# Projections with rows along the PSUM bank, and a group's values moved by GpSimd

**Profile.** How to read it: one execution, slowest core, us unless ns; L and a number is a source line. 1 busy time by engine, 2 the same in 40 slices (tenths; PEclk the granted TensorE clock), 3 DMA queues, 4 the chain that set the end, 5 groups by cost and what they waited for, 6 DMA issues and landing times.

```text
span 2414.8 us, 36047 instructions
## 1 busy us (share of the span) xinstructions
PE 2254.6 (93%) x12664; PEld 1220.6 (51%) x12664; DVE 1464.6 (61%) x3257; ACT 1183.2 (49%) x2273; POOL 506.3 (21%) x646
## 2 busy tenths in 40 slices
PE   6688898999999999999899999989898999999998
PEld 5455554545455455555555555545443444444443
DVE  6767787857667576787877778777752221221222
ACT  5465677645556465565666666576861101011010
POOL 4433323212312122131312222122220000000000
PEclk8699898999999999999999999999999999999999
DMA  5000324312313123231413133243323000000000
GB/s 179 1 1 19 104 82 164 103 47 72 117 42 114 35 58 120 80 108 53 144 53 112 54 106 116 78 122 98 100 61 97 0 18 0 14 5 5 13 1 18
DMA packets 135122, 163.59 MB, mean 68 GB/s; under 512 B 41616, under 2 KB 96912, under 8 KB 134672
## 3 DMA queue, kind: packets, MB, share of 16 engines
q1 hardware_dynamic: 134944, 161.29, 21.7%
HBM read 94.51 MB, written 53.35 MB: 61 GB/s over the span
## 4 chain that ended last, share of the span: by engine, by line
PE 76%; DMA 6%; DVE 6%; ACT 4%; SPq 3%; issue 2%; POOL 1%; ACTq 0%; POOLq 0%; DVEq 0%
PE ps L1505 15%; PE ps L1443 10%; PE ps L1516 7%; PE ps L1413 7%; PE ps L1397 7%; PE ps L1422 5%; PE ps L1458 5%; PE ps L1367 3%; PE ps L1286 3%; DMA scr_q<-big 3%; PE ps L1372 3%; PE ps L1467 2%; PE ps L1490 2%; PE ps L1378 1%; DVE peaks L2086 1%
## 5 line engine op out<-in xcount | busy, mean ns | idle before, releaser
L2086 DVE TENSOR_REDUCE peaks<-ps 128x4 f32<-128x512 f32 x960 | 625.0, 681 | 220.3 <-PE ps L1367 91.3
L1697 ACT ACTIVATE big<-ps 128x512 f32<-128x512 f32 x960 | 551.5, 603 | 362.7 <-PE ps L1397 252.9
L1901 POOL TENSOR_SCALAR_AFFINE_SELECT big<-big 128x512 f32<-128x512 f32 x384 | 248.3, 660 | 1010.6 <-ACT big L1697 1010.2
L1505 PE MATMUL ps<-xt,big 128*128 128x512 f32 x896 | 390.1, 593 | 2.8 <-issue 2.8
L1397 PE MATMUL ps<-big 99*128 99x512 bf16 (+3 forms) x1536 | 347.5, 305 | 23.5 <-ACT big L1697 18.2
L1443 PE MATMUL ps<-big,xt 128*128 128x512 f32 (+1 forms) x768 | 295.7, 497 | 0.5 <-DVE peaks L2086 0.2
L1505 PEld LDWEIGHTS ps<-xt,big 128*128 128x128 f32 x896 | 168.8, 190 | 209.3 <-issue 208.2
L1413 PE MATMUL ps<-big,vs 128*32 128x512 f32 (+3 forms) x3072 | 247.7, 450 | 11.5 <-POOL big L1901 8.2
L1786 ACT ACTIVATE t<-ps 128x512 f32<-128x512 f32 x56 | 33.5, 598 | 457.6 <-PE ps L1505 457.6
L1686 ACT ACTIVATE ps<-cbf 128x512 f32<-128x512 bf16 x384 | 230.8, 605 | 37.3 <-DVE peaks L2086 31.5
L2142 DVE SCALAR_TENSOR_TENSOR t<-rest,t 128x512 f32<-128x512 f32 x56 | 38.7, 691 | 280.4 <-PE ps L1505 276.8
(11 more groups left out here) (225 smaller groups left out, 2906.2 us busy)
## 6 DMA issues: line engine op xcount, KB each, us to landing
big<-scr_q SPq DMA_DIRECT2D x96, 384.0 KB, 4.1
scr_q<-big SPq DMA_DIRECT2D x48, 384.0 KB, 2.9
scr_q<-big SPq DMA_DIRECT2D x48, 256.0 KB, 3.1
recb<-scr_sums SPq DMA_DIRECT2D x96, 128.0 KB
big<-scr_k SPq DMA_DIRECT2D x48, 192.0 KB, 3.3
big<-in_ffn_gu SPq DMA_DIRECT2D x14, 512.0 KB, 6.2
scr_q<-big SPq DMA_DIRECT2D x48, 128.0 KB, 3.2
ctxt<-ots SPq DMA_DIRECT2D x192, 32.0 KB
```

What stands on the lines that cost most here:

```text
L1505: mm = pe.matmul(bank_of(kind, n, m), wgu[:, m // 2, c, way, m % 2 * P:(m % 2 + 1) * P], xt[:, c, :], start=(c == 0), stop=(c == DC - 1))
L1697: act.activation(probs[:, i * S:(i + 1) * S], bank_of("exp", g, i), ACT.Exp, scale=1.0 / 16 if attn_of(n) == 1 else 0.25).then_inc(made["p ...
L1901: pool.affine_select(block_, block_, [[0, GQ], [1, P]], ALU.is_ge, zero, base=0, channel_multiplier=-1).then_inc(made["cut"], 1)
L2086: dve.tensor_reduce(to, blocks, AX.X, ALU.max, negate=True).then_inc(made["negmax"], 1)
```

**Old kernel.**

- time, median of 3: 2406.73 us (2395.95 to 2408.65)
- profiled execution: its time, its span: 2416.49 us, 2414.8 us
- TensorE busy: 2254.6 us, 93%
- VectorE busy: 1464.6 us, 61%
- ScalarE busy: 1183.2 us, 49%
- GpSimd busy: 506.3 us, 21%
- mean granted TensorE clock: 0.963
- chain that ended last: PE 76%, DMA 6%, DVE 6%, ACT 4%, SPq 3%, issue 2%, POOL 1%

**Reference program.**

```python
def _rope(x, theta_base):
    b, h, s, d = x.shape
    inv_freq = 1.0 / theta_base ** (jnp.arange(0, d, 2, dtype=jnp.float32)[:d // 2] / d)
    freqs = jnp.arange(s, dtype=jnp.float32)[:, None] * inv_freq[None, :]
    cos = jnp.cos(freqs).astype(x.dtype)
    sin = jnp.sin(freqs).astype(x.dtype)
    x1, x2 = (x[..., :d // 2], x[..., d // 2:])
    return jnp.concatenate([x1 * cos - x2 * sin, x2 * cos + x1 * sin], axis=-1)
q = (x @ Wq).reshape(b, s, NHQ, HEAD_DIM).transpose(0, 2, 1, 3)
k = (x @ Wk).reshape(b, s, NHKV, HEAD_DIM).transpose(0, 2, 1, 3)
v = (x @ Wv).reshape(b, s, NHKV, HEAD_DIM).transpose(0, 2, 1, 3)
q = _rope(q, THETA)
k = _rope(k, THETA)
qg = q.reshape(b, NHKV, q_per_kv, s, HEAD_DIM)
scores = jnp.einsum('bkgqd,bkmd->bkgqm', qg, k) / np.sqrt(HEAD_DIM)
scores = jnp.where(causal, scores, -jnp.inf)
attn = jax.nn.softmax(scores, axis=-1)
out = jnp.einsum('bkgqm,bkmd->bkgqd', attn, v)
out = out.reshape(b, NHQ, s, HEAD_DIM).transpose(0, 2, 1, 3).reshape(b, s, HIDDEN)
return out @ Wo
```

**Patch.** The query and key projections swap their operands, so that channels lie on the partitions and rows of x along the bank; the values alone keep rows on the partitions, in one bank. The five transposes of the rotated chunks of an iteration go. Rope becomes, chunk by chunk, a swapped copy of the two halves by ScalarE, one multiplication with the cosines, one with the signed sines and an addition by VectorE; the tables of cosines and sines are transposed once for each base. The move of a group's sums is issued alone by SyncE, directly behind ots, and the four moves of its heads by GpSimd. The order in which side work is dealt out changes with the pieces: in an iteration all projections and chunks of the next batch come ahead of the output product of the batch before.

```diff
 def prepared(n):
     items = [(0.45, ("xt", "a", n, c)) for c in range(DC)]
-    late = []
-    for j in range(TJ):
-        for half in range(2):
-            for c in range(DC):
-                items.append((0.86 if half == 0 else 0.43, ("proj", n, j, half, c)))
-                if late and c % 2:
-                    items.append((0, late.pop(0)))
-            items.append((0, ("fill", n, j, half)))
-        late = [("rope", n, j, 0), ("rope", n, j, 1)]
-    return items + [(0, i) for i in late] + [(0.45, ("chunk", n, c)) for c in CHUNKS]
+    for nth, c in enumerate(CHUNKS):
+        if nth == 2:
+            items += [(0.9, ("vproj", n, j)) for j in range(TJ)] + [(0, ("vals", n))]
+        items += [(0.86, ("proj", n, c, k)) for k in range(DC)] + [(0, ("chunk", n, c))]
+    return items
...
-            def move_heads(g):
-
-                n, c = g // 8, g % 8 // 2
+            def move_sums(g):
+
                 sp.wait_ge(made["ot"], counted("ot", g))
-                free = heads_free(n) if g % 8 == 0 else None
-                if free:
-                    sp.wait_ge(made[free[0]], counted(free[0], *free[1]))
                 if g:
                     sp.wait_ge(recs_out, 16 * g)
-                at = GQ * HD * (g % 2)
-                for h in range(GQ):
-                    sp.dma_start(heads[n % 2][at + h * HD:at + (h + 1) * HD, c, :], ots[32 * h:32 * h + HD, :]).then_inc(moved, 16)
-                sp.dma_start(sums[:], ots[HD:P:32, :]).then_inc(moved, 16)
+                sp.dma_start(sums[:], ots[HD:P:32, :]).then_inc(sums_in, 16)
...
-            def project(n, j, half_, c):
-                lo, hi = ((0, 512), (512, QKV))[half_]
-                if c == 0:
+            def project(n, c, k):
+
+                if k == 0:
                     pe.wait_ge(made["xt"], counted("xt", "a", n, DC - 1))
                     pe.wait_ge(proj_in, 16 * attn_of(n))
-                    bank_for("proj", n, j, half_)
-                mm = pe.matmul(bank_of("proj", n, j, half_)[:, 0:hi - lo], xt[:, c, j * P:(j + 1) * P], wp[:, c, lo:hi],
-                               start=(c == 0), stop=(c == DC - 1))
-                if c == DC - 1:
+                    bank_for("proj", n, c)
+                mm = pe.matmul(bank_of("proj", n, c), wp[:, k, c * P:(c + 1) * P], xt[:, k, :], start=(k == 0), stop=(k == DC - 1))
+                if k == DC - 1:
                     mm.then_inc(made["proj_full"], 1)
 
-            def turn_chunk(n, c):
-                pe.wait_ge(made["rope"], counted("rope", n, TJ - 1))
-                bank = bank_for("chunk", n, c)
-                turn_tiles(bank, lambda j: r[:, j, c * P:(c + 1) * P]).then_inc(made["chunk_full"], 1)
+            def project_values(n, j):
+                if j == 0:
+                    pe.wait_ge(made["xt"], counted("xt", "a", n, DC - 1))
+                    pe.wait_ge(proj_in, 16 * attn_of(n))
+                    bank_for("vproj", n)
+                for k in range(DC):
+                    mm = pe.matmul(bank_of("vproj", n)[:, j * P:(j + 1) * P], xt[:, k, j * P:(j + 1) * P], wp[:, k, QK:QKV],
+                                   start=(j == 0 and k == 0), stop=(k == DC - 1), skip_group_check=True)
+                if j == TJ - 1:
+                    mm.then_inc(made["vproj_full"], 1)
+
+            def turn_tables(A):
+                pe.wait_ge(rope_in, 16 * A)
+                bank = bank_for("tabs", A)
+                turn_tiles(bank, lambda j: ropet[:, j].rearrange("p w k -> p (w k)")).then_inc(made["tabs_full"], 1)
...
-            def fill(n, j, half_):
-                act.wait_ge(made["proj_full"], counted("proj_full", n, j, half_))
-                bank = bank_of("proj", n, j, half_)
-                if half_ == 0:
-                    before = (n, j - 1) if j else (n - 1, TJ - 1)
-                    if before[0] >= 0:
-                        act.wait_ge(made["turned"], counted("turned", *before))
-                    act.activation(a[:, 0:512], bank, ACT.Copy).then_inc(made["filled"], 1)
+            def rotations(A):
+
+                act.wait_ge(made["tabs_full"], counted("tabs_full", A))
+                if A == 2:
+                    act.wait_ge(made["rope"], counted("rope", NB - 1, CHUNKS[-1]))
+                bank = bank_of("tabs", A)
+                act.activation(cs[0:64, 0, :], bank[0:64], ACT.Copy)
+                act.activation(cs[64:P, 0, :], bank[0:64], ACT.Copy)
+                act.activation(cs[0:64, 1, :], bank[64:P], ACT.Copy, scale=-1.0)
+                act.activation(cs[64:P, 1, :], bank[64:P], ACT.Copy).then_inc(made["rotations"], 1)
+
+            def swap(n, c):
+
+                act.wait_ge(made["proj_full"], counted("proj_full", n, c))
+                if n:
+                    act.wait_ge(made["rest"], counted("rest", n - 1, c))
+                if c == CHUNKS[1] and n >= 3 and attn_of(n - 3) < 3:
+                    act.wait_ge(made["y_full"], counted("y_full", "f", n - 3, TJ - 1))
+                if n == 0 and c == CHUNKS[0]:
+                    act.wait_ge(weights["attn1"], 48)
+                bank = bank_of("proj", n, c)
+                if attn_of(n) == 1:
+                    act.activation(r[0:64, c, :], bank[64:P], ACT.Identity, bias=bias_c[64:P, c:c + 1])
+                    act.activation(r[64:P, c, :], bank[0:64], ACT.Identity, bias=bias_c[0:64, c:c + 1]).then_inc(made["swap"], 1)
                     return
-                if j == 0:
-                    act.wait_ge(made["pv_full"], counted("pv_full", 8 * (n - 2) + 7, 1))
-                act.activation(a[:, 512:QK], bank[:, 0:P], ACT.Copy)
-                act.activation(vs[:, n % 2, j, :, 0:HD], bank[:, P:2 * P].rearrange("p (h d) -> p h d", h=NKV),
-                               ACT.Copy).then_inc(made["filled"], 1)
+                act.activation(r[0:64, c, :], bank[64:P], ACT.Copy)
+                act.activation(r[64:P, c, :], bank[0:64], ACT.Copy).then_inc(made["swap"], 1)
+
+            def fill_values(n):
+                act.wait_ge(made["vproj_full"], counted("vproj_full", n))
+                act.wait_ge(made["pv_full"], counted("pv_full", 8 * (n - 2) + 7, 1))
+                act.activation(vs[:, n % 2, :, :, 0:HD], bank_of("vproj", n).rearrange("p (j h d) -> p j h d", j=TJ, h=NKV), ACT.Copy
+                               ).then_inc(made["vfilled"], 1)
 
             def first_part(n, c):
                 slot = flow.slot[n, c]
-                act.wait_ge(made["chunk_full"], counted("chunk_full", n, c))
+                act.wait_ge(made["rope"], counted("rope", n, c))
                 if flow.written_by[n, c] > 1:
                     act.wait_ge(parts_out[slot], 48 * (flow.written_by[n, c] - 1))
-                act.activation(qp[:, slot, 0, :], bank_of("chunk", n, c), ACT.Copy).then_inc(made["hi"], 1)
+                act.activation(qp[:, slot, 0, :], r[:, c, :], ACT.Copy).then_inc(made["hi"], 1)
...
+            def move_heads(g):
+
+                n, c = g // 8, g % 8 // 2
+                pool.wait_ge(made["ot"], counted("ot", g))
+                free = heads_free(n) if g % 8 == 0 else None
+                if free:
+                    pool.wait_ge(made[free[0]], counted(free[0], *free[1]))
+                at = GQ * HD * (g % 2)
+                for h in range(GQ):
+                    pool.dma_start(heads[n % 2][at + h * HD:at + (h + 1) * HD, c, :], ots[32 * h:32 * h + HD, :]).then_inc(heads_in, 16)
...
             def invert(g):
-                dve.wait_ge(moved, 80 * (g + 1))
+                dve.wait_ge(sums_in, 16 * (g + 1))
                 dve.reciprocal(sums[:], sums[:]).then_inc(made["rec"], 1)
 
             def scale_heads(n, c):
 
                 dve.wait_ge(recb_in, 16 * (8 * n + 2 * c + 2))
-                dve.wait_ge(moved, 80 * (8 * n + 2 * c + 2))
+                dve.wait_ge(heads_in, 64 * (8 * n + 2 * c + 2))
                 dve.tensor_tensor(heads[n % 2][:, c, :], heads[n % 2][:, c, :], recb[:], ALU.mult).then_inc(made["ctn"], 1)
...
 
-            def fill(n, j, half_):
-                dve.wait_ge(made["proj_full"], counted("proj_full", n, j, half_))
-                if n == 0 and j == 0:
+            def add_values(n):
+                dve.wait_ge(made["vproj_full"], counted("vproj_full", n))
+                if n == 0:
                     dve.wait_ge(clearing, 2)
-                    dve.wait_ge(weights["attn1"], 32)
-                bank = bank_of("proj", n, j, half_)
-                if half_ == 0:
-                    dve.tensor_tensor(a[:, 0:512], bank, bias_qkv[:, 0:512], ALU.add).then_inc(made["added"], 1)
-                    return
-                if j == 0 and n >= 2:
+                    dve.wait_ge(weights["attn1"], 48)
+                if n >= 2:
                     dve.wait_ge(made["pv_full"], counted("pv_full", 8 * (n - 2) + 7, 1))
-                dve.tensor_tensor(a[:, 512:QK], bank[:, 0:P], bias_qkv[:, 512:QK], ALU.add)
```

(101 more changed lines are left out.)

146 lines of the change are left out of this document (84 added, 62 removed).

**Outcome.** Faster: a run takes 1.3% less time than it did.

The kernel after takes 2377.15 us (2371.27 to 2381.51, four runs), the kernel before 2407.69 us beside it: a ratio of 0.987, with a 95% interval of 0.984 to 0.990, so about 31 us less. The two profiled executions lie further apart, 2369.5 against 2414.8 us of span, so differences between traces are to be read as larger than those of the medians.

What follows compares the result with a forecast made beforehand. TensorE was taken to bound the attention stretch: its sum of minus 31 us (projections plus 2, turns minus 34, tables plus 1), plus 4 for late cuts, minus 8 for sums and SyncE, gave minus 35: 2372 us, range 2340 to 2412.

Steps and rivals of the forecast that it cites:

- That TensorE bounds the attention stretch: From 240 to 1880 us, the twelve batches' attention, TensorE is busy for 1549.14 of 1640 us, so its work counts.
- The price of the transposes: On TensorE, 240 turns of the chunks' tiles of r go, at 0.142 us each: minus 34 us.
- The projections' own cost: On TensorE, the projections go from 301.9 to 304 us, plus 2 us, with the 128-column calls at 59 us.
- The moves: Minus 8 us for sums no longer queued behind four moves and a freer SyncE; plus 4 us for late cuts.
- The fear that GpSimd's issues are slow: Way to the slower side: issues well over 1 us, masked probabilities late in many groups, about 2430 us; slower has chance 0.14.
- cuts that come late: TensorE's waits for the cuts of the probabilities, 8.2 us before the change, grow: plus 4 us.
- The sum: All terms together give minus 35 us for the kernel, hence 2372 us.
- That little changes ahead of the attention stretch: Before and behind the stretch from 240 to 1880 us little changes; no size given.

**Why the prediction was right in its number, and wrong in its terms.**

**The main cause.** The kernel gains 31 us (2408 to 2377) because TensorE, which bounds it, loses work and waits: with the four moves of a group left on SyncE the new projections with their new dealing of side work take 2358 us, 50 us less. Putting the 240 removed transposes back as dead work costs 21 us. The rest, about 29 us, comes and goes with the dealing: with the next batch's chunks mixed into the output product again the new form takes 2388 us, 30 us more. Of the 50 us, 19 are given back, as a collision between VectorE and GpSimd that the moves on GpSimd bring about.

The traces say the same for iterations 2 to 8, where the kernel before takes 949.1 us and the one with the moves on SyncE 895.3. Of the 53.8 us, 23 are TensorE's idle time (31.5 to 8.5 us). By an estimate from the rows, 14 are its 140 transposes at 0.10 us, and 17 are its clock: before, the granted clock was at the lower of its two levels (0.5) for 34.1 us of that stretch, each time around waits of 1.5 to 3.1 us, and in the other kernel never; at half the clock that is worth half of 34.1 us. So a wait of TensorE cost more than its own length, and no term of the prediction had the clock.

**That TensorE bounds the attention stretch** was right. Dead transposes on it lengthened the kernel, and in iterations 2 to 8 by as much (13.7 us) as its busy time grew (14.5 us).

**The price of the transposes** was mis-sized. The prediction took 0.142 us each, the busy time of a group divided by its count, and 34 us in all. The time of the kernel says 0.09 us each and 21 us. One record of a transpose lasts 0.27 us, so they overlap each other and the matmuls beside them, and a group's busy time also counts what its neighbours would fill without it. The dead transposes write a bank that the projection then overwrites and have no reader, so a real one, which is read, may cost somewhat more; that was not tried.

**The projections' own cost**, forecast as 2 us more, came out as 4.3 us less in the rows (301.9 to 297.6). The 128-column matmuls took 50.8 us where the group of 136 columns had led to 59.

**The dealing of side work** has no term in the prediction, though the diff showed it: that is the step that failed. Before, the next batch's chunk splits ran between the quarters of the output product, and VectorE had splits, sums and layer norm at once. TensorE idled 3.3 to 7.2 us in each of the four iterations 5 to 8; with the new form and dealing, moves on SyncE, it idles 1.0 to 2.1. The dealing alone, in the old form, brings 9 us and not 29. Then the transposes into a bank wait for VectorE's split to free it (5.8 us in four iterations), a step that the new form does not have. So form and dealing pay together. That the freed bank is the reason for the smaller gain is read from the waits; no run isolates it. Two things stay open. The run with mixed dealing also moved projection matmuls and rope between the quarters, which the kernel before did not, so 29 us may be more than the old dealing would cost the new form. And the change gives the model of the engines new durations (an issue of a shift 350 and 400 ns in place of 700, for one), from which every engine's order follows; no run varied them alone.

**The moves** were forecast as 8 us gained against 4 lost. Alone, in the kernel before, they change nothing (ratio 1.0017, 0.9996 to 1.0039). The fear that GpSimd's issues are slow was unfounded (484 ns each), and cuts that come late are not what they cost. In the changed kernel they cost 19 us: 2377 us against 2358 us with the same moves on SyncE. GpSimd's additions of the bias to x stand behind the four moves and so start only about 0.5 us ahead of VectorE's scaling of the heads, where they start 1.4 us ahead with the moves on SyncE; the scaling then lasts 5.0 us instead of at most 1.6, and row maxima behind it come late. With the moves left on GpSimd and only those additions put behind the next cut, the kernel takes 2358 us as well. So the collision is the whole cost of the moves. It hurts only in four of seven places, in the iterations of the second attention, where TensorE runs out of other work; in the first attention's three iterations with a long scaling two are no longer than without and one is 0.8 us longer. Those four iterations are 17.8 us longer in sum. TensorE waits 11.7 us for these maxima and idles 10.9 us more in all; and it is busy 6.9 us longer with the same work, since its granted clock is at 0.5 for 13.7 us around the ends of three of the four waits.

**The sum** of minus 35 us met minus 31 by luck, because errors cancelled: about 29 us of dealing left out, less the transposes' 13 us too many, and 19 us of collision where 4 us of gain stood. That little changes ahead of the attention stretch held: the first group's result comes at 309.4 us instead of 300.9, but the last one of the first iteration at 391.2 instead of 399.0.

**What to carry to other kernels.**

Price removed work on the bounding engine below its busy-time share, and confirm it by adding dead work of the same form. Price a wait of TensorE above its length: look at the granted clock behind it, since here 10.9 us of added idle time cost 17.8 us. Read a changed order of work in a diff as a term of its own; here it was worth as much as the work removed. After moving instructions to another engine, list the maxima beside the medians of every group: seven durations of 5 us in a group whose median stayed 0.69 us were 19 us of the kernel.

**What the runs showed of the hardware.**

A VectorE tensor_tensor with both inputs in SBUF, started 0.52 us after the first of four back-to-back GpSimd tensor_tensor additions, took 4.97 us: it ended 0.55 us behind the fourth. In the kernel after and in the one with the turns back there are 14 scalings that started 0.14 to 1.02 us into such a run of four, that is, during the first addition, and all took 4.5 to 5.3 us against a median of 0.69. With the moves on SyncE the scalings started 1.42 to 1.63 us into it, during the second addition; they took 0.67 to 1.63 us. Where they were held the four additions took 5.4 us instead of 4.94, as if VectorE had been let in between two of them; in the two places where they were not held (0.67 us), the second addition took 2.0 us instead of 1.27, so that GpSimd waited. In the kernel before none started under 3.2 us into the run, and none took over 1.82 us. One scaling with the mixed dealing started 0.06 us in and took only 1.75 us, so the start alone does not decide; what does was not tried. The Trainium skill, SBUF — State Buffer, section SBUF: two separate sides, says that a VectorE instruction with two SBUF inputs and a GpSimd instruction that reads SBUF exclude each other: whichever starts first has the shared ports for its whole instruction, and the other is fully blocked. The trace agrees that one fully holds up the other. It adds that the block can last over several GpSimd instructions, and in the two places where GpSimd waited, its addition had started 0.14 us ahead of VectorE's scaling by the profile, so there the order of the recorded starts does not tell who waits. VectorE's reductions from PSUM, 681 ns in the mean before and after, show no such change.

TensorE's granted clock fell at the ends of single waits, inside iterations 5 to 8 of the kernel after, in which it was busy for 479.85 of 495.90 us. There it idled 2.92 us for the row maxima until 1051.86 us and had 0.5, the lower of its two levels (1.2 GHz), from 1052.90 to 1056.30 us; at the fourth such wait, of the same length, it had 0.5 for 6.8 us, and at the third it stayed at the upper level; what decides was not tried. The same iterations without these waits, with GpSimd's additions later, had the upper level throughout and 472.97 us of busy time instead of 479.85.

The Trainium skill, SBUF — State Buffer, section SBUF: two separate sides, also warns that DMAs issued by GpSimd wait for their descriptors while VectorE runs an instruction in a two-port mode. No such cost shows here: the moves landed in a median 2.0 us, and their issues took at most 0.72 us. Which of them met such an instruction was not looked at.
